# Layer 0 feed forward of a gated cross-attention stack: where its expert biases are added, how its routing is cut, and which way its first expert product runs

## The diff under test

- The first product of an expert is turned: the weights' 128 x 128 blocks are stationary and the turned rows move, so that the hidden values come out with features on the partitions. Bias and Gelu are then one ACT instruction per block of 128 features, with the bias of the partition, which DVE copies beside; the turning of the hidden values and its copy are gone. The bias array is laid out anew on the host.
- The first product's weights are loaded for each slot tile in the loop, into one of four buffers, and no longer kept for all experts.
- The output bias is added by DVE when it takes the second product out of PSUM. The matrix of shares, its transpose, its product and the addition to hs leave the attention's epilogue, which has 4 jobs for 6.
- The routing of a batch is cut in three: maximum, sum and scaling in slot 12, the search for the two largest in slot 13, the rest in slot 15.
- SP issues the stores of the loop.
- In layer 1, the last batch's 16 indirect row scatters move from the end of the routing block to the start of the expert block.

```diff
-                route["scatter"](pool, BATCH - 1, 1, 0)
-                route["scatter"](pool, BATCH - 1, 1, 1)
...
+                sp.dma_start(keep["b2"][:, :, :], dram["L0fb2"]).then_inc(S["experts_loaded"], 16)
                 for e in range(E):
-                    for n in ("w1", "w2"):
-                        w = keep[n][:, e, :]
-                        src = dram["L0f" + n][e]
-                        sp.dma_start(w.rearrange("p (k f) -> p k f", f=src.shape[1]),
-                                     src.rearrange("(k p) f -> p k f", p=P)).then_inc(S["experts_loaded"], 16)
-                sp.wait_ge(S["experts_loaded"], 16 * (2 * E + 1))
+                    sp.dma_start(keep["w2"][:, e, :].rearrange("p (k f) -> p k f", f=D),
+                                 dram["L0fw2"][e].rearrange("(k p) f -> p k f", p=P)).then_inc(S["experts_loaded"], 16)
+                sp.wait_ge(S["experts_loaded"], 16 * (E + 2))
...
+            w1 = [sb(f"w1_{i}", [P, KT, F], ctx=inner) for i in range(4)]
+            rows = [sb(f"rows{i}", [P, D], ctx=inner) for i in range(4)]
...
+                    def load(n, b):
+
+                        wait(sp, S["hidden"], n - 3)
+                        sp.dma_start(rows[b][:, :], dram["m_slots"][bass.ds(n * P, P), :]
+                                     ).then_inc(S["stream"][b], 16)
+                        e = sp.value_load(keep["tile_expert"][0:1, bass.ds(n, 1)], min_val=0, max_val=E - 1)
+                        sp.dma_start(w1[b][:, :, :], dram[L + "w1"][bass.ds(e, 1), :, :].rearrange(
+                            "a (k p) f -> p (a k) f", p=P)).then_inc(S["stream"][b], 16)
+
+                    def store(n, par):
+                        sp.wait_ge(S["copied"], n + 1)
+                        sp.dma_start(dram["m_results"][bass.ds(n * P, P), :], y[par][:, :]
+                                     ).then_inc(S["stored"][par], 16)
+                    with sp.Fori(1, SLOT_TILES // 4) as i:
+                        for b in range(4):
+                            load(4 * i + b, b)
+                            store(4 * i + b - 3, 1 - b % 2)
...
-                    def hidden(n, par, e):
+                    def hidden(n, b):
+                        par = b % 2
                         pe.wait_ge(S["turn_copied"], n + 1)
 
-                        wait(pe, S["hidden_biased"], n - 1)
-                        for k in range(KT):
-                            mm = nc.tensor.matmul(hp[par][:, :], mT[par][:, k * P:(k + 1) * P],
-                                                  w1[:, bass.ds(e, 1), k * F:(k + 1) * F].rearrange("p a f -> p (a f)"),
-                                                  start=(k == 0), stop=(k == KT - 1))
+                        wait(pe, S["act"], n - 1)
+                        for f in range(FT):
+                            for k in range(KT):
+                                mm = nc.tensor.matmul(hp[par][:, f * P:(f + 1) * P], w1[b][:, k, f * P:(f + 1) * P],
+                                                      mT[par][:, k * P:(k + 1) * P], start=(k == 0), stop=(k == KT - 1))
                         mm.then_inc(S["hidden"], 1)
 
-                    def turn_hidden(n, par):
...
+                    def run(n, quarter, b, more=True, lead=1):
+                        hidden(n, b)
                         if more:
-                            turn_rows(n + 1, half + par, 1 - par)
+                            turn_rows(n + 1, quarter + (b + 1) // 4, (b + 1) % 4)
                         if lead >= 1:
-                            turn_hidden(n - 1, 1 - par)
-                        if lead >= 2:
-                            outputs(n - 2, par, expert(n - 2))
+                            outputs(n - 1, 1 - b % 2, expert(n - 1))
...
+                    def take_bias(n, par, e):
+
+                        wait(dve, S["act"], n - 1)
+                        wait(dve, S["hidden_biased"], n)
+                        nc.vector.memset(keep["scratch"][:, 0:1], 0.0)
+                        nc.vector.tensor_copy(own_bias[par][:, :], b1[:, bass.ds(e, 1), :].rearrange("p a f -> p (a f)")
+                                              ).then_inc(S["hidden_biased"], 1)
+
+                    def copy_turned(n, par):
+                        dve.wait_ge(S["turned"], n + 1)
+                        wait(dve, S["hidden"], n - 1)
+                        nc.vector.tensor_copy(mT[par][:, :], tp[:, :]).then_inc(S["turn_copied"], 1)
+
+                    def finish(n, half, par, e):
+                        dve.wait_ge(S["y"], n + 1)
+
+                        wait(dve, S["stored"][par], 16 * half)
+                        wait(dve, S["copied"], n)
+                        nc.vector.memset(keep["scratch"][:, 1:2], 0.0)
+                        nc.vector.tensor_tensor(y[par][:, :], yp[par][:, :],
+                                                keep["b2"][:, bass.ds(e, 1), :].rearrange("p a f -> p (a f)"), ALU.add
+                                                ).then_inc(S["copied"], 1)
...
+                    def run(n, half, par, more=True, lead=1):
+                        take_bias(n, par, expert(n))
+                        if more:
+                            copy_turned(n + 1, 1 - par)
+                        if lead >= 1:
+                            finish(n - 1, half - 1 + par, 1 - par, expert(n - 1))
...
                     def gelu(n, par):
+                        act.wait_ge(S["hidden"], n + 1)
                         act.wait_ge(S["hidden_biased"], n + 1)
 
-                        wait(act, S["back"], n - 1)
-                        nc.scalar.activation(hid[par][:, :], pre[par][:, :], ACT.Gelu).then_inc(S["act"], 1)
-
-                    def store(n, half, par):
-                        act.wait_ge(S["y"], n + 1)
-
-                        wait(act, S["stored"][par], 16 * half)
-                        nc.scalar.copy(y[par][:, :], yp[par][:, :]).then_inc(S["copied"], 1)
-                        act.wait_ge(S["copied"], n + 1)
-                        act.dma_start(dram["m_results"][bass.ds(n * P, P), :], y[par][:, :]
-                                      ).then_inc(S["stored"][par], 16)
+                        wait(act, S["y"], n - 1)
+                        for f in range(FT):
+                            ins = nc.scalar.activation(hT[par][:, f * P:(f + 1) * P], hp[par][:, f * P:(f + 1) * P],
+                                                       ACT.Gelu, bias=own_bias[par][:, f:f + 1])
+                        ins.then_inc(S["act"], 1)
...
+                    for t in range(QT):
+                        for k in range(K):
+                            nc.gpsimd.indirect_dma_start(
+                                dram["x_slots"], bass.IndirectOffsetOnAxis(keep["slot_of"][1][:, t, k:k + 1], 0),
+                                keep["rows"][1][:, t, :], None, bounds_check=E * CAP - 1, oob_is_err=False
+                            ).then_inc(S["scattered"][1], 16)
                     by_groups(pool, run)
...
+                            if fns.get("epi_more"):
+                                fns["epi_more"](dve, h, c - 1)
...
                 if j == 3:
-                    mm = nc.tensor.transpose(epi[0:E, t * P:(t + 1) * P], comb[:, t, :], keep["ident"][:, :])
-                if j == 5:
                     mm = nc.tensor.matmul(epi[:, t * D:(t + 1) * D], oT[:, t * P:(t + 1) * P], wo[:, :],
                                           start=True, stop=True)
-                if j == 4:
-                    mm = nc.tensor.matmul(epi[:, t * D:(t + 1) * D], combT[:, t * P:(t + 1) * P], b2[:, :],
-                                          start=True, stop=True)
             return mm
...
-        def route(dve, c):
+        def route(dve, c, part):
...
+            if part == 0:
+                logits = epi[:, 0:QT * E].rearrange("p (t e) -> p t e", t=QT)
+                nc.vector.tensor_reduce(nm[:, :], logits, AX.X, ALU.max, negate=True).then_inc(S["route_max"], 1)
+                dve.wait_ge(S["route_exp"], c + 1)
+                linked(nc.vector.tensor_reduce(tot[:, :], e[:, :, :], AX.X, ALU.add))
+                linked(nc.vector.reciprocal(rtot[:, :], tot[:, :]))
+                linked(nc.vector.tensor_tensor(e[:, :, :], e[:, :, :],
+                                               rtot[:, :].unsqueeze(2).to_broadcast([P, QT, E]), ALU.mult))
+                return nc.vector.memset(keep["scratch"][:, 3:4], 0.0)
+            if part == 1:
+                take_wait()
+                for t in range(QT):
+                    ins = nc.vector.max(top[:, t, :], e[:, t, :])
+                linked(ins)
+                take_wait()
+                for t in range(QT):
+                    ins = nc.vector.max_index(idx[:, t, :], top[:, t, :], e[:, t, :])
+                linked(ins)
+                return
             linked(nc.vector.tensor_copy(idf[:, :, :], idx[:, :, :]))
```

(101 more changed lines are left out.)

53 lines of the change are left out of this document (12 added, 41 removed).

## What the kernel has to compute

```python
def _forward(hs, q_w, q_b, k_w, k_b, v_w, v_b, o_w, o_b, router_w, router_b, w1, b1, w2, b2):
    B, S, _ = hs.shape
    Q = (hs @ q_w + q_b).reshape(B, S, H, HD).transpose(0, 2, 1, 3)
    K = (hs @ k_w + k_b).reshape(B, S, H, KPH).transpose(0, 2, 1, 3)
    V = (hs @ v_w + v_b).reshape(B, S, H, KPH).transpose(0, 2, 1, 3)
    scores = jnp.einsum('bhsk,bhtk->bhst', Q[..., :KPH], K) / math.sqrt(KPH)
    attn = jax.nn.softmax(scores, axis=-1)
    ao = jnp.einsum('bhst,bhtv->bhsv', attn, V)
    ao = ao.transpose(0, 2, 1, 3).reshape(B, S, H * KPH)
    ao = jnp.concatenate([ao, jnp.zeros((B, S, D - LAT), ao.dtype)], axis=-1)
    mla_out = ao @ o_w + o_b
    probs = jax.nn.softmax(mla_out @ router_w + router_b, axis=-1)
    topw, topi = jax.lax.top_k(probs, TOPK)
    topw = topw / (topw.sum(-1, keepdims=True) + 1e-08)
    combine = jnp.sum(jax.nn.one_hot(topi, E, dtype=probs.dtype) * topw[..., None], axis=-2)
    h1 = jnp.einsum('bsd,edf->ebsf', mla_out, w1) + b1[:, None, None, :]
    h1 = jax.nn.gelu(h1, approximate=False)
    h2 = jnp.einsum('ebsf,efd->ebsd', h1, w2) + b2[:, None, None, :]
    moe_out = jnp.einsum('bse,ebsd->bsd', combine, h2)
    return hs + 0.3 * moe_out
```

## The kernel as it stood

| | |
|---|---|
| time, median of 3 (lowest, highest) | 5300.53 us (5288.02, 5303.69) |
| profiled execution: its time, its span | 5297.21 us, 5295.3 us |
| busy over the span: PE, PEld, DVE, ACT, POOL | 4043.2, 2796.1, 2997.5, 2066.8, 1294.6 us |
| layer 0 latent attention, steady part (630 to 1110 us) | 480 us: PE 396.9, DVE 334.7, ACT 187.0 busy; granted clock 0.85 |
| its end, slot numbers, weight loads (1110 to 1166 us) | 56 us: PE 23.4 busy; clock 0.57 |
| scatter of the rows (1166 to 1265 us) | 99 us: POOL 62.6 busy, PE 0 |
| expert loop (1265 to 1562 us) | 297 us: PE 294.8, DVE 118.3, ACT 71.3 busy; granted clock 0.99; DMA 0.19 of the queues' time |
| gathering the results (1562 to 1680 us) | 118 us: POOL 64.9 busy |

### Its profile

One profiled execution on the slowest core, in us unless ns is written; L12 is line 12 of the kernel. 1 busy time (PEld: TensorE's weight loads), 2 busy tenths in 40 slices (PEclk: granted clock), 3 DMA queues, 4 the chain that ended last, 5 costly groups with the idle time before them and its releaser, 6 DMA issues. The chain is left out here.

```text
span 5295.3 us, 85483 instructions
## 1 busy us (share of the span) xinstructions
PE 4043.2 (76%) x24668; PEld 2796.1 (53%) x24669; DVE 2997.5 (57%) x8695; ACT 2066.8 (39%) x4726; POOL 1294.6 (24%) x1681
## 2 busy tenths in 40 slices
PE   5787388854981999999959837778979999967606
PEld 3554255522751666666648725555646666643205
DVE  4666577731333666777743357773136666663685
ACT  2777133411220555555512214443125555532471
POOL 3443111113004033333324424441100000010161
PEclk8999688866995999999979969999989999988858
DMA  5443322222115210000008744341010000010001
GB/s 122 89 91 68 104 51 47 51 102 73 63 60 177 75 48 31 12 10 7 2 24 214 200 126 90 82 86 28 0 32 19 14 16 17 12 54 0 0 0 64
DMA packets 222251, 312.84 MB, mean 59 GB/s; under 512 B 39943, under 2 KB 175455, under 8 KB 213794
## 3 DMA queue, kind: packets, MB, share of 16 engines
q1 hardware_dynamic: 183970, 264.37, 19.1%
q0 software_dynamic: 27648, 36.18, 2.9%
q10 hardware_dynamic: 10368, 9.44, 0.5%
HBM read 190.21 MB, written 138.94 MB: 62 GB/s over the span
## 5 line engine op out<-in xcount | busy, mean ns | idle before, releaser
L1031 POOL DMA_INDIRECT x_slots<-L1fh,L1fslot_of x256 | 252.5, 986 | 78.3 <-issue 78.3
L1319 DVE TENSOR_REDUCE L3nmax<-L3score 128x1 f32<-128x512 f32 x256 | 174.6, 682 | 144.5 <-PE L3score L457 142.8
L1906 PE MATMUL L3fb<-L3fdownT,x 128*128 128x256 f32 x384 | 87.1, 388 | 218.1 <-DVE x L1874 217.8
L1327 ACT ACTIVATE L1prob<-L1score,L1nmax 128x256 f32<-128x256 f32 x512 | 239.1, 477 | 31.8 <-DVE L1nmax L569 18.8
L569 DVE TENSOR_REDUCE L1nmax<-L1score 128x2 f32<-128x512 f32 x256 | 174.8, 683 | 114.2 <-PE L1score L460 93.2
L2540 DVE CUSTOM_DVE_ANT_0 L0masked<-L0score,L0maskrows 128x256 f32<-128x256 f32 x512 | 192.2, 420 | 78.7 <-issue 75.7
L392 ACT COPY L1pT<-L1ptp 128x512 f32<-128x512 f32 x256 | 150.2, 587 | 204.2 <-PE L1ptp L473 195.5
L2545 DVE TENSOR_REDUCE L2nmax<-L2score 128x2 f32<-128x512 f32 x256 | 170.9, 686 | 98.3 <-PE L2score L2733 97.0
L577 PE MATMUL L1work<-L1stream,L1wkv 128*128 128x256 f32 x512 | 125.3, 389 | 128.4 <-DMA L1stream<-in_ctxT 126.0
L392 ACT COPY L3pT<-L3ptp 128x512 f32<-128x512 f32 x256 | 150.2, 587 | 167.5 <-PE L3ptp L473 167.2
L2655 ACT ACTIVATE L0fprobT<-L0ftscore 128x512 f32<-128x512 f32 x256 | 147.5, 602 | 169.2 <-PE L0ftscore L2750 167.7
(11 more groups left out here) (523 smaller groups left out, 11090.5 us busy)
## 6 DMA issues: line engine op xcount, KB each, us to landing
L1fwgu<-in_L1fwgu SPq DMA_DIRECT2D x64, 384.0 KB, 4.1
L0ks<-k_parts SPq DMA_DIRECT2D x96, 128.0 KB
L1fwd<-in_L1fwd SPq DMA_DIRECT2D x64, 192.0 KB, 4.2
L2ks<-k_parts SPq DMA_DIRECT2D x96, 128.0 KB
x_slots<-L1empty SPq DMA_DIRECT2D x8, 1344.0 KB, 14.8
L1fxs<-x_slots SPq DMA_DIRECT2D x64, 168.0 KB, 4.6
m_slots<-L0fnothing SPq DMA_DIRECT2D x9, 1024.0 KB, 11.2
moe0rows<-m_slots SPq DMA_DIRECT2D x72, 128.0 KB, 2.0
```

The lines of the kernel that those rows point to most:

```text
L1031: nc.gpsimd.indirect_dma_start(dram["x_slots"], bass.IndirectOffsetOnAxis(slot_of[par][:, t, k:k + 1], 0), rows[par][:, t, :], None, bound ...
L1319: return nc.vector.tensor_reduce(nmax[:, p, 0:1], bank[:, :], AX.X, ALU.max, negate=True)
L1327: ins = nc.scalar.activation(prob[:, t * SEQ:(t + 1) * SEQ], bank[:, t * SEQ:(t + 1) * SEQ], ACT.Exp, bias=nmax[:, p, t:t + 1], accum_out= ...
L1906: mm = nc.tensor.matmul(yp[q % 2][:, 0:D], oq[q % 2][:, k * P:(k + 1) * P], wT["down"][:, k, :], start=(k == 0), stop=(k == FT - 1))
```

## Measured

About level: a run takes 0.39% less time than it did.

The change makes the kernel a little faster: 5270.99 us median against 5291.76 us, ratio 0.9961 with a 95% interval of 0.9951 to 0.9971. That is about 21 us, where 95 us were forecast, and it lies outside the forecast range of 5165 to 5255 us. The profiled execution took 5270.36 us with a span of 5268.5 us, 26.8 us under the span before.

A forecast was written before the change was run, and what follows sets the result against it. It took TensorE to bound the expert loop, the chain between engines the attention, and POOL's scatter the dispatch. Gains of 43 + 50 + 4 - 2 = 95 us gave 5205 us, range 5165 to 5255 us.

The forecast's parts named there:

- TensorE sets the loop's time, and the 43.2 us of the hidden values' transposes, 0.6 us a tile, leave: Expert loop: TensorE, busy 294.8 of 297 us, sets the time; removing the transposes gives 43 us.
- counted nothing: Expert loop: the turned product's sixteen passes would take 1.75 us against 1.9 us a tile; no gain was counted.
- the new load can feed the loop as it goes three tiles ahead: Expert loop: 512 KB a tile, landing after 11.0 us, would just feed 3.7 us a tile.
- the strongest way to the other side: Expert loop: weights landing after 18 us stretch a tile to 6 us, add 140 us, about 5390 us; slower had 0.03.
- 39 us of TensorE's work and half of the 50 us wait leave the attention, worth 50 us, and 4 us more at its end: Attention: 39 + 25 us leave, of which 50 us were taken; the pipeline's end gives 4 us more.
- The half wait that was added for the cut routing: Attention: about half of TensorE's 50.1 us routing wait should go, with comparison lines off VectorE and the remaining routing cut.
- dispatch stays, but for 2 us of first weights: Dispatch: set by POOL's scatter, it stays; the loop's first weights cost 2 us.
- the moved scatter of layer 1 trades its place for nothing: Layer 1: the moved scatter trades its place against the meeting of the engines, for no gain.

## Afterwards

### Why the prediction was wrong: the expert loop lost 43 us where a gain of 43 us was forecast

**The main cause of the small gain is the order in SP's program, together with the 3.7 us that a load of 512 KB takes.** The changed kernel streams the first product's weights, 512 KB for each of 72 tiles, and puts the loads of tile m behind the store of tile m-4, which waits for that tile's second product. From DVE's taking of that product to TensorE's turning of tile m it took 6.3 us in the timeline: 2.4 us until the weights' load was issued and 3.7 us until it had landed. TensorE has less than that to do in the same time (the first products of tiles m-2 and m-1, 1.8 us each, a second product, 1.7 us, and a turn, 0.2 us: 5.5 us, of which 0.5 us lay before DVE's start), so it waits, and the loop ran at 4.7 us a tile, for 4.1 us before. The wait itself is 0.43 us a tile; another 0.48 us a tile stand between the turn that waited and the next product, most likely because TensorE's sequencer then loads the expert's number late, which no run shows by itself. With the stores one place later, the same loads and the same bytes, the loop fell from 343.1 to 275.0 us, and the whole to a ratio of 0.9817 to the kernel before, for 0.9961. With the loads left out from the fifth tile on and SP's order as it was, it took 274.6 us, ratio 0.9808: so neither the transfer of an early load nor the order without the large load costs anything that can be measured.

The Trainium skill, "DMA: Bandwidth & Descriptors", section "Anatomy of one DMA — SWDGE (gpsimd) path", gives about 2.0 us fixed plus the bytes over 436 GB/s, for DMAs issued by GpSimd. That is an estimate of 3.2 us for 512 KB and 2.3 us for 128 KB. These loads, issued by SP, landed in 3.7 and 2.0 us: they differ by 1.7 us where the fit has 0.9 us. The Trainium skill, "DMA: Bandwidth & Descriptors", section "Rules for kernel authors", says to issue a DMA early and to wait for it late. The trace agrees: with the later stores the loop took 275.0 us for 343.1 us.

**The step "TensorE sets the loop's time, and the 43.2 us of the hidden values' transposes, 0.6 us a tile, leave".** It failed in its condition, as told, and also in size. With TensorE full, the distances between the starts of its groups are what each group costs. One tile of the kernel before:
```profile
1346.23 0.38 PE L800 MATMUL moe0tp<-ident,moe0rows 128*128 128x128 f32 x2
1346.45 0.60 PE L818 MATMUL moe0htp<-ident,moe0hid 128*128 128x128 f32 x4
1346.88 1.89 PE L826 MATMUL moe0yp<-moe0w,moe0hT 128*128 x8
1348.61 1.88 PE L809 MATMUL moe0hp<-moe0w,moe0mT 128*128 x4
1350.33 0.38 PE L800 MATMUL moe0tp<-ident,moe0rows 128*128 128x128 f32 x2
```
and one of the changed kernel with its stores a place later:
```profile
1341.61 0.38 PE L804 MATMUL moe0tp<-ident,moe0rows 128*128 128x128 f32 x2
1341.83 1.89 PE L823 MATMUL moe0yp<-moe0w,moe0hT 128*128 x8
1343.55 1.95 PE L815 MATMUL moe0hp<-moe0mT,moe0w 128*128 128x128 f32 x16
1345.34 0.38 PE L804 MATMUL moe0tp<-ident,moe0rows 128*128 128x128 f32 x2
```
The tile goes from 4.10 us (the forecast had it at about 4.0) to 3.73 us, and the loop from 300 to 275 us: 25 us and not 43. The hidden values' transposes, a busy time of 0.60 us, stood for 0.43 us (1346.45 to 1346.88), since a record lasts from entry to drain and the group's last one drains under the next group. The turned product costs 1.79 us (1343.55 to 1345.34) where the old one cost 1.72 (1348.61 to 1350.33), 0.07 us more. The forecast had it at 1.75 us, worked out from the distance of layer 1's passes, but held this against 1.9 us, which is the old product's busy time; so it counted nothing and thought that the safe side, where a small loss lay. The passes themselves were well judged: the sixteen with 128 stationary columns follow each other in 0.112 us ((1.95 - 0.27) / 15), the eight of layer 1 with 96 in 0.110 us ((1.04 - 0.27) / 7).

The Trainium skill, "TensorE: Matmul & The Clock Gate", section "LDWEIGHTS (loading the stationary operand)", says that a load's time goes with the columns and not with the rows, at P / 1.2 ns, which is 107 ns for 128 columns and 80 ns for 96. The distance of 0.112 us is 5% above the figure for 128; with 96 columns it is 0.110 us and not 0.080, so the difference between 128 and 96 does not show in the pace of these passes of 128 moving columns.

**The step "the new load can feed the loop as it goes three tiles ahead".** The forecast took this for given unless such a load landed after 18 us, which was named as the strongest way to the other side, at 5390 us. The right part was suspected for the wrong reason: four buffers allow three tiles of lead, but SP issues in program order, and a store that waits leaves a part of that lead: the weights of tile m were issued 3.9 us ahead of their turn (1401.64 to 1405.53), where three tiles at 3.73 us are 11 us. The landing was 3.7 us; the 11.0 us taken from the trace before were those of sixteen loads issued together.

**The step "39 us of TensorE's work and half of the 50 us wait leave the attention, worth 50 us, and 4 us more at its end".** The attention lost 42.1 us in the two profiled executions. Executions differ here: with the same code in this stage it took 592.3 and 596.0 us as before, and 550.2, 550.4 and 544.4 us as changed, so the gain is 42 to 52 us for 54. The sum is near, but its parts are not where they were put. Up to the thirteenth batch, while the pipeline is full, the copies of the batches' outputs were 30.7 us apart on the mean and are now 28.9 us apart, so about 20 us come from there and not 50; from the thirteenth to the last it took 72.8 us and now 54.0 us, so 19 us come from the end and not 4. That they meet in the sum is luck. The half wait that was added for the cut routing brought nothing that can be measured: with the routing in one piece again, everything else the same, the kernel measured 0.9944 for 0.9961, no slower. TensorE's wait for the routing went, from 50.1 to 1.5 us, but DVE then waited longer for the scores. That leaves the removed products and additions, and with them the new slots of the jobs that stay (the one that waits for the routing is in slot 14, and was in slot 13); no run takes these apart.

**The step "dispatch stays, but for 2 us of first weights".** Right: 101.8 us from the first scatter to the first turned rows, for 98.7 us, where 2 us more were forecast, though half of the weight loads left that stage.

**The step "the moved scatter of layer 1 trades its place for nothing".** Wrong: moved alone in the kernel before, it gave 26 us (ratio 0.9950). To trade places for nothing, the expert block would have to need the scattered rows at once. It begins with shared tiles, and its first routed rows were turned 48 us after its start; so the scatter left a stretch in which all engines waited for POOL and went under work that was there already.

In sum the terms were -43, -54, +2 and 0 us, and measured in the profiled executions +43, -42, +3 and -31 us, with 2 us more in gathering. The stretch that holds the scatter's gain is 31 us shorter in the changed kernel's profiled execution, and 23 to 26 us shorter in those of four other kernels with the moved scatter: that is what the scatter gives, and the rest is a difference between executions.

With the stores one place later the kernel took 5208 us, near the 5205 us of the forecast. That is luck too: the loop gave 25 us for 43, and the scatter 23 to 26 us for nothing.

### What to carry to other kernels

When an engine issues both loads and stores, write down for each load which wait stands in front of it in program order, and what is left of the buffers' lead after it; a store moved one place back was worth 68 us in the loop here, three times what the whole change brought. On a full engine, a group costs the distance from its start to the next group's start, not its busy time; a new form's cost worked out from distances is to be held against the old form's distance, not against its busy time. Before a block's last job is called unmovable or its move worthless, look at when the next block first needs it.

### What the runs showed of the hardware

- 512 KB loads landed 3.7 us after issue at 166 GB/s and 3.8 us at 213 GB/s; 128 KB stores and loads took 1.7 and 2.0 us without them, and 2.5 and 2.4 us beside them at 213 GB/s.
- In float32 a pass of 128 moving columns follows the one before in 0.110 us with 96 stationary columns and in 0.112 us with 128; sixteen such passes took 1.79 us and four of 512 columns 1.72 us from start to next start, so turning a product of these sizes cost 4% of its TensorE time.
- Gelu in four instructions of 128 columns, with the bias in each, took 1.14 us a tile on ScalarE against 0.63 us in one of 512 columns; with TensorE full that is hidden.
